# Turning the softmax maxima's parts two items later, and copying a unit's output bank one exponential earlier

## The chip, the cores and the metric

The kernel runs on one core of a Trainium2 chip. The metric is the device time of one execution in microseconds (us), the median over several executions. Three executions of the kernel before took 470.23 to 471.4 us, median 471.08 us.

## The reference

Four conditioned blocks are applied in a row to `x` of shape (2, 512, 128): a gated linear recurrence with 8-bit quantised inputs and ternary weights, an attention block with 16 heads of 8 features and an MLP, a masked two-way MLP with a feed-forward part, and a causal attention block with an MLP. The change touches the two attentions only. Cut to what matters:

```python
h = layernorm(x) * (1 + scale) + shift
qkv = (h @ w_qkv).reshape(B, N, 3, HEADS, hd)
q, k, v = (qkv[:, :, i].transpose(0, 2, 1, 3) for i in range(3))
s = einsum("bhqd,bhkd->bhqk", q, k) * hd ** -0.5      # layer 3: causal, -inf above the diagonal
o = einsum("bhqk,bhkd->bhqd", softmax(s), v)
x = x + gate * (o.transpose(0, 2, 1, 3).reshape(B, N, D) @ w_proj + b_proj)
```

Both attentions work on the 2 x 512 tokens of `x`; that of the last block has a causal mask.

## The kernel before, in words

Every engine runs its own list of instructions in the order written; semaphores tie the lists together. Nothing reorders the lists at run time, apart from weight loads that TensorE pulls ahead.

**A unit** is one batch entry and a group of four heads; an attention has 8 units. q and k are split into bf16 pieces, which lie in stacks of rows (`stacks`, a part of the tile `big`), so that one bf16 matmul with a contraction over 64 rows gives a score of nearly float32 accuracy.

**Maxima.** For each unit the scores are first computed with queries on the partitions (L1457; in the causal attention two small matmuls with `cmask`, L1454, put the mask in first) and VectorE takes the negated row maximum of a bank (L949). A unit has 16 such items in the full attention and 12 in the causal one, narrower there: (query tile, heads, width) with widths of 128, 256, 384 and 512.

**Parts.** When a unit's last maximum is there, GpSimd splits the maxima into three bf16 parts (L431 to L434, `max_parts`). The item "parts" then has TensorE turn them (L1425), VectorE copy them into `nmp` (L954), and SyncE issue a DMA (L329) that writes them as rows of the stack of q. So the maximum is subtracted by the score matmul itself.

**Slots.** The second computation of the scores has keys on the partitions. An attention runs through 64 slots s, eight for a unit u = s // 8: slot s is key tile kt = s // 2 % 4 and pair of heads p = s % 2. In a slot TensorE makes the scores of two heads (L1493), then the items that `schedule` has given to the slot, and in odd slots the product of exponentials and values of the key tile before (`probs_out`, L1471; in slot 8u+1 that of key tile 3 of unit u-1, in slot 8u+3 that of key tile 0 of unit u). ScalarE takes the exponential of each slot's scores (L1180). In the causal attention GpSimd then zeroes the block above the diagonal of each slot's exponentials (L443), and it does `max_parts` of unit u+1 between its work for slot 8u+2 and for slot 8u+3.

The score matmul of the first slot of a unit waits for that unit's DMA:

```python
if kt == 0 and p == 0:
    pe.wait_ge(sem(f"a{a}_mrow{u % 2}"), 16 * (u // 2 + 1))
if s >= 2:
    pe.wait_ge(sem(f"a{a}_p"), s - 1)
```

**The ring.** All items (maxima, parts, "out", and the turns and the projection at the end) share three PSUM banks in turn, so an item's TensorE part waits until the item three before it has been consumed. TensorE and VectorE walk the same list.

**The output bank.** The four products of a unit add up in PSUM bank 6. `unit_out(u - 1)` is ScalarE's copy of that bank (L1155). It waits for the product of key tile 3 of unit u-1, and the product of key tile 0 of unit u, in slot 8u+3, waits for it. The item "out" of slot 8u+5 turns the copy (L1430), and VectorE divides it by the row sums (L964, L965).

Of the kernel before, what the change touches and what calls it, by code (L numbers as in the profile page):

```python
# [57 lines left out]
def build(nc, x_in, out, wa_in, w0_in, w1_in, w2_in, w3_in, row0_in, rowa_in, rowg_in, col_in, mask_in, c_in, ident_in,  # L58
          cmask_in, inv_in, sel_in, fill_in):
    with ExitStack() as ctx:  # L60
# [5 lines left out]
        def sem(name):  # L66
            if name not in sems:
                sems[name] = ctx.enter_context(nc.semaphore(name))
            return sems[name]
# [152 lines left out]
        def max_steps(causal):  # L222

            steps = []
            for qt in range(TB):
                w = 128 * (qt + 1) if causal else S
                for hs in ([0, 2], [1, 3]) if 2 * w <= 512 else ([0], [1], [2], [3]):
                    steps.append((qt, hs, w))
            return steps

        START = {16: {1: ("q",), 3: ("k",), 5: ("v",), 6: ("q_high",), 8: ("k_high",), 9: ("low",)}, 12: {0: ("q_high", "k_high", "low")}}
        OUTSIDE = ("q", "k", "v", "q_high", "k_high", "low", "norm")
        LAG = 2
        EARLY = {52: "o_turn", 54: "proj", 60: "n_turn"}
        COPIED, MODULATED, NORMED = 54, 62, 57
        TURNS = [(n, b) for n, _, _ in SEQ for b in range(B) if b or n not in (1, 5)]
        MLP_NO = {n: i for i, n in enumerate(MLPS)}

# [3 lines left out]
        def schedule(n):  # L242
# [10 lines left out]
            def advance(to):  # L253
                nonlocal at
                while at < min(to, len(maxima)):
                    slots[-1] += [(item, 1) for item in START[n].get(at, ())]
                    slots[-1].append(maxima[at])
                    at += 1
                    if at > n and at % n == LAG:
                        slots[-1].append(("parts", at // n - 1))  # L260
# [17 lines left out]
        def ring_place(n_max, item):  # L278

            ring_items = [x for slot in schedule(n_max) for x in slot if x[0] not in OUTSIDE]  # L280
            return ring_items.index(item)
# [188 lines left out]
        def _(dve):  # L470
# [128 lines left out]
            def clip(i0, i1):  # L599

                def f():
                    for i in range(i0, i1):
                        _, w, at, n, _ = PARTS[i]
                        dve.wait_ge(sem("rounded"), i + 1)
                        v.tensor_scalar(w[:, at:at + n], w[:, at:at + n], MAGIC + 1.0, MAGIC - 1.0, ALU.min,
                                        ALU.max).then_inc(sem("clipped"), 1)
                return f
# [378 lines left out]
        def _(act):  # L986
# [65 lines left out]
            def table(func):  # L1052

                s_.activation(warm[:], ones[:, 0:1], func)
# [73 lines left out]
            def modulate(n, b, src, name, count):  # L1128

                l, k, _ = NORMS[n]  # L1130
                act.wait_ge(sem(name), count)
                if n == 0:
                    act.wait_ge(sem("gates"), 3)
                s_.activation(hT[:, b], src, ACT.Identity, bias=modc[:, l - 1, k, b:b + 1],  # L1134
                              scale=modc[:, l - 1, k + 1, b:b + 1]).then_inc(sem("n_hT"), 1)

            for n, kind, layer in SEQ:
                if kind == "att":
                    a, causal = (0, False) if layer == 1 else (1, True)
                    for b in range(B):  # L1140
                        modulate(n, b, bank[TURN_BANK], "n_T", TURNS.index((n, b)) + 1)
                        for qk in range(2):
                            i = 2 * b + qk
                            act.wait_ge(sem(f"a{a}_qk"), i + 1)
                            s_.copy(spl[:, qk, 0, b], bank[QK_BANKS[i]]).then_inc(sem(f"a{a}_hi"), 1)
                        for qk in range(2):
                            i = 2 * b + qk
                            act.wait_ge(sem(f"a{a}_r"), i + 1)
                            s_.copy(spl[:, qk, 1, b], resid[:, qk]).then_inc(sem(f"a{a}_mid"), 1)
                    def unit_out(u):  # L1150

                        act.wait_ge(sem(f"a{a}_pv"), TB * (u + 1))
                        if u >= 2:
                            act.wait_ge(sem(f"a{a}_otok"), u - 1)
                        s_.copy(oT[:, u % 2], bank[6]).then_inc(sem(f"a{a}_pvs"), 1)  # L1155

                    def turned_output(b):

                        r = ring_place(len(max_steps(causal)), ("o_turn", b))
                        act.wait_ge(sem(f"a{a}_ring"), r + 1)  # L1160
                        s_.copy(hT[:, b], bank[RING[r % len(RING)]]).then_inc(sem(f"a{a}_oTs"), 1)

                    e = 0
                    table(ACT.Exp)
                    for u in range(8):
                        for kt in range(TB):
                            q0 = 128 * kt if causal else 0
                            for p in range(2):
                                if kt == 1 and p == 1 and u >= 1:
                                    unit_out(u - 1)  # L1170
                                if e == COPIED:
                                    turned_output(0)
                                if e == MODULATED:
                                    r = ring_place(len(max_steps(causal)), ("n_turn", 0))
                                    modulate(n + 1, 0, bank[RING[r % len(RING)]], f"a{a}_ring", r + 1)
                                e += 1
                                act.wait_ge(sem(f"a{a}_sc"), e)
                                if TB * u + kt >= 2:
                                    act.wait_ge(sem(f"a{a}_pv"), TB * u + kt - 1)
                                s_.activation(P[:, kt % 2, 2 * p:2 * p + 2, q0:S], E[(e - 1) % 2][:, :, q0:S], ACT.Exp,  # L1180
                                              scale=SCALE).then_inc(sem(f"a{a}_p"), 1)
                    unit_out(7)
                    table(MLPS[n + 1]["func"])
                    turned_output(1)
                else:
                    m = MLPS[n]
                    for b in range(B):
                        if (n, b) in TURNS:
                            modulate(n, b, bank[b], "n_T", TURNS.index((n, b)) + 1)
                        for c in range(m["n"]):  # L1190
                            i = m["n"] * b + c
                            act.wait_ge(sem(f"n{n}_h"), i + 1)
                            s_.activation(hid[:, b, c], bank[2 + i % 4], m["func"],  # L1193
                                          bias=col[:, m["bias"] + c:m["bias"] + c + 1]).then_inc(sem(f"n{n}_hid"), 1)
                    if n + 1 in MLPS and MLPS[n + 1]["func"] != m["func"]:
                        table(MLPS[n + 1]["func"])
# [399 lines left out]
```

## Time and profile before

| what | value |
|---|---|
| median of three executions | 471.08 us (470.23 to 471.4) |
| the profiled execution's own time | 471.42 us |
| its span | 469.7 us |
| busy: TensorE, VectorE, ScalarE, GpSimd | 306.5, 309.3, 241.0, 134.5 us |
| full attention, from its first slot's scores | from about 196.4 us |
| causal attention, from its first slot's scores | from about 369.5 us |
| one unit's period, full attention | 12.37 us (227.05 to 239.42) |
| one unit's period, causal attention | 9.24 us (379.20 to 388.44) |

Times in the rows are microseconds from the start of the profiled execution's span. The chain that ended last is a walk back from the last instruction to what released each step. An engine with a name that ends in "ld" or "q" is TensorE's weight load or an engine's sequencer. The same tile can go by two names: E, the banks of the scores that are exponentiated, is `pe`; the ring's banks are `ps`; `scr` holds the exponentials and the copied output.

### The profile page before, as it was taken

The numbers are of one execution on the slowest core, as the hardware profiler recorded it, in microseconds if no ns is written. First come the engines' busy times: TensorE is split into PE (matmuls) and PEld (weight loads), VectorE is DVE, ScalarE is ACT, GpSimd is POOL, SyncE is SP. The second block draws the span as 40 slices with busy tenths as digits, with TensorE's granted clock in tenths as the row PEclk, the third lists the DMA queues.
The fourth block names the chain that finished last, engine by engine and source line by source line (L and its number), as shares of the span: only waits on it lengthen the run. The fifth ranks groups of instructions, "written<-read, shape, count | busy, mean of one in ns | idle before, by whom it ended". The sixth has DMA issues, their size and how long they took to land.

```text
span 469.7 us, 5838 instructions
## 1 busy us (share of the span) xinstructions
PE 306.5 (65%) x1953; PEld 147.6 (31%) x1954; DVE 309.3 (66%) x791; ACT 241.0 (51%) x422; POOL 134.5 (29%) x237
## 2 busy tenths in 40 slices
PE   0014854532064636788888887876767899899686
PEld 0002722421023422112222232554443444344264
DVE  0678788777868666978888862343476778876230
ACT  3267844663375323256676678434243366765542
POOL 0112119751344530000000004118330244444420
PEclk9999975555556777579999999999797599999899
DMA  7950052000000043100000000000027000000001
GB/s 244 418 225 0 1 134 47 1 0 0 1 1 1 0 134 89 48 1 3 1 3 2 3 2 1 0 1 0 0 59 202 11 5 3 3 3 5 2 0 45
DMA packets 12139, 19.96 MB, mean 42 GB/s; under 512 B 2599, under 2 KB 11051, under 8 KB 11435
## 3 DMA queue, kind: packets, MB, share of 16 engines
q1 hardware_dynamic: 12108, 19.59, 13.2%
q8 instruction: 15, 0.25, 0.2%
q14 instruction: 16, 0.12, 0.1%
HBM read 12.51 MB, written 0.52 MB: 28 GB/s over the span
## 4 chain that ended last, share of the span: by engine, by line
PE 40%; DVE 32%; ACT 12%; POOL 7%; issue 7%; DMA 1%; SPq 1%; DVEq 0%; ACTq 0%; POOLq 0%
DVE nm L949 11%; PE ps L1471 9%; PE ps L1457 5%; PE pe L1383 4%; PE ps L1524 4%; PE pe L1493 4%; POOL rstd L343 2%; PE ps L1430 2%; DVE st L527 2%; ACT scr L1067 2%; DVE xn L537 2%; PE ps L1254 1%; DMA big<-in_wa 1%; ACT junk L1059 1%; PE pe L1348 1%
## 5 line engine op out<-in xcount | busy, mean ns | idle before, releaser
L949 DVE TENSOR_REDUCE nm<-ps 128x1 f32<-128x512 f32 (+2 forms) x224 | 131.8, 646 | 30.6 <-PE ps L1457 29.6
L1180 ACT ACTIVATE scr<-pe 128x1024 f32<-128x1024 f32 (+3 forms) x128 | 107.5, 867 | 75.7 <-PE pe L1493 74.6
L1457 PE MATMUL ps<-big 64*128 64x512 bf16 (+3 forms) x256 | 70.8, 377 | 11.7 <-DVE nm L949 11.7
L1471 PE MATMUL ps<-scr 128*32 128x512 f32 (+3 forms) x512 | 60.3, 543 | 9.0 <-ACT scr L1155 7.5
L343 POOL TENSOR_TENSOR rstd<-var,half 128x4 f32<-128x4 f32 x26 | 28.5, 1098 | 102.2 <-DVE var L532 77.4
L1493 PE MATMUL pe<-big 64*128 64x512 bf16 (+3 forms) x256 | 49.9, 360 | 2.2 <-ACT scr L1180 1.6
L443 POOL TENSOR_SCALAR_AFFINE_SELECT scr<-scr 128x256 f32<-128x256 f32 x64 | 25.7, 407 | 38.5 <-ACT scr L1180 37.2
L431 POOL CAST nm<-nm 128x16 bf16<-128x16 f32 x16 | 3.1, 196 | 116.2 <-DVE nm L949 116.2
L1457 PEld LDWEIGHTS ps<-big 64*128 64x128 bf16 x256 | 20.5, 99 | 39.0 <-DVE nm L949 33.7
L1493 PEld LDWEIGHTS pe<-big 64*128 64x128 bf16 x256 | 13.5, 94 | 53.1 <-ACT scr L1180 30.1
L537 DVE TENSOR_SCALAR xn<-x_tok,mv,rstd 128x128 f32<-128x128 f32 x60 | 17.1, 347 | 15.8 <-POOL rstd L343 15.8
L1454 PE MATMUL ps<-cmask 64*128 64x128 bf16 (+1 forms) x192 | 25.0, 253 | 3.7 <-DVE nm L949 2.3
L1383 PE MATMUL pe<-hT,w 128*128 128x512 f32 x48 | 24.8, 641 | 3.5 <-ACT hT L1134 3.5
L1193 ACT ACTIVATE scr<-pe,col 128x512 f32<-128x512 f32 x24 | 16.3, 688 | 14.6 <-PE pe L1383 14.6
L1471 PEld LDWEIGHTS ps<-scr 128*32 128x32 f32 x512 | 10.6, 109 | 25.3 <-ACT scr L1180 9.7
L978 DVE TENSOR_TENSOR x_tok<-x_tok,ps 128x512 f32<-128x512 f32 x6 | 4.1, 688 | 21.6 <-PE ps L1524 21.5
L1254 PE MATMUL pe<-ident,xn 128*128 128x128 f32 x20 | 4.6, 373 | 20.6 <-ACT xn L1067 13.0
L1059 ACT ACTIVATE junk<-scr 128x128 f32<-128x128 f32 x24 | 7.1, 297 | 20.8 <-DVE scr L660 20.7
L1067 ACT ACTIVATE scr<-scr,magic,q 128x128 f32<-128x128 f32 x32 | 12.7, 480 | 9.5 <-DVE q L681 9.5
L1134 ACT ACTIVATE hT<-ps,modc 128x512 f32<-128x512 f32 x8 | 6.2, 776 | 20.4 <-PE ps L1254 20.3
L964 DVE RECIPROCAL rec<-ps 128x16 f32<-128x16 f32 x16 | 4.0, 252 | 18.8 <-PE ps L1430 18.8
L1454 PEld LDWEIGHTS ps<-cmask 64*128 64x128 bf16 x192 | 12.3, 98 | 11.6 <-DVE nm L949 7.2
(222 smaller groups left out, 582.8 us busy)
## 6 DMA issues: line engine op xcount, KB each, us to landing
big<-tern SPq DMA_DIRECT2D x48, 128.0 KB, 2.4
big<-in_wa SPq DMA_DIRECT2D x1, 2304.0 KB, 12.5
w<-in_w SPq DMA_DIRECT2D x2, 1152.0 KB, 19.3
big<-in_wa SPq DMA_DIRECT2D x1, 1344.0 KB, 6.2
big<-in_w SPq DMA_DIRECT2D x1, 1024.0 KB, 14.3
w<-in_w SPq DMA_DIRECT2D x1, 896.0 KB, 19.9
rowg<-in_rowg SPq DMA_DIRECT2D x1, 832.0 KB, 18.2
row<-in_row SPq DMA_DIRECT2D x1, 640.0 KB, 14.5
```

The source lines that it names most:

```text
L343: nc.gpsimd.tensor_tensor(dst, src, half[0:src.shape[0], 0:n], ALU.pow).then_inc(sem(done), 1)
L443: nc.gpsimd.affine_select(block_, block_, [[0, 2], [1, 128]], ALU.is_ge, 0.0, base=0, channel_multiplier=-1).then_inc(sem(f"a{a}_low"), 1)
L537: last = v.tensor_scalar(xn[:, t], x_tok[:, t], mv[:, t, 0:1], rstd[:, t:t + 1], ALU.subtract, ALU.mult)
L949: v.tensor_reduce(dst, src[:, 0:w * len(hs)].rearrange("p (h w) -> p h w", w=w), AX.X, ALU.max, negate=True).then_inc(sem(f"a{a}_max"), 1)
L1067: last = s_.activation(dst[:, t], src[:, t], ACT.Identity, bias=magic[:, 0:1], scale=q4[:, 3, m, t:t + 1])
L1180: s_.activation(P[:, kt % 2, 2 * p:2 * p + 2, q0:S], E[(e - 1) % 2][:, :, q0:S], ACT.Exp, scale=SCALE).then_inc(sem(f"a{a}_p"), 1)
L1383: t_.matmul(bank[2 + i % 4], m["w"][:, m["at"] + c * D:m["at"] + (c + 1) * D], hT[:, b], start=True, stop=True).then_inc(sem(f"n{n}_h"), 1)
L1454: t_.matmul(diagonal, cmask[row:row + 64, m], above.broadcast_to([64, len(hs), 128]), start=(m == 0), stop=False, skip_group_check=True)
L1457: last = t_.matmul(dst[:, k * wd:(k + 1) * wd], stack_of(a, 0, b, HG * g + h, qt * 128, (qt + 1) * 128), stack_of(a, 1, b, HG * g + h, 0, ...
L1471: last = t_.matmul(bank[6][32 * h:32 * h + 32, q0:S], V[b][:, kt, HG * g + h, :], P[:, kt % 2, h, q0:S], start=(kt == 0), stop=(kt == TB - 1),
L1493: last = t_.matmul(E[s % 2][:, j, q0:S], stack_of(a, 1, b, h, kt * 128, (kt + 1) * 128), stack_of(a, 0, b, h, q0, S), start=True, stop=True)
L1524: last = t_.matmul(bank[6 + b][:, i * D:(i + 1) * D], hid[:, b, c, i * D:(i + 1) * D], gated_w(n, b, c), start=(c == 0), stop=(c == m["n"] ...
```

## The change

Two numbers change. `LAG` says after which item of the next unit the item "parts" stands: behind the second of them before, behind the fourth after. And ScalarE's `unit_out(u - 1)` stands ahead of the unit's third exponential (slot 8u+2) instead of its fourth (slot 8u+3).

```diff
-        LAG = 2
+        LAG = 4
...
-                                if kt == 1 and p == 1 and u >= 1:
+                                if kt == 1 and p == 0 and u >= 1:
                                     unit_out(u - 1)
```

The items of the slots 8u+4 to 8u+7 become the following; "m0" to "m7" are the maxima of unit u+2, "parts" is that of unit u+1, and "out" (from u = 1 on) that of unit u-1.

```
                 slot 8u+4        slot 8u+5            slot 8u+6        slot 8u+7
full, before     m0 m1 parts      m2 m3 out            m4 m5            m6 m7
full, after      m0 m1            m2 m3 parts out      m4 m5            m6 m7
causal, before   m0 m1 parts      m2 out               m3 m4            m5
causal, after    m0 m1            m2 out               m3 parts m4      m5
```

Ahead of slot 0, the parts of unit 0 also move two maxima back. The parts of unit 7 stay in slot 53, in both attentions.

## Rows read from the trace of the kernel before

**Rows 1.** The page: span and TensorE's busy time, and the granted clock in 40 slices.

```profile
span 469.7 us, 5838 instructions
...
PEclk9999975555556777579999999999797599999899
```

**Rows 2.** The chain, causal attention, one unit: start us, us, what.

```profile
384.37 0.23 POOL nm L434
...
384.73 0.22 PE ps L1425
...
387.01 0.16 PE pe L1493 x2
...
387.64 3.15 DVE nm L949 x6
```

**Rows 3.** Timeline, causal attention, same unit: start us, us, engine, line, shapes [idle before].

```profile
376.57 0.21 DVE L954 COPY nmp<-ps 64x128 bf16<-64x128 bf16 x1
...
378.41 5.05 DVE L949 TENSOR_REDUCE nm<-ps 128x2 f32<-128x512 f32 x9 [0.69 <-PE ps L1457]
...
379.20 0.39 PE L1493 MATMUL pe<-big 64*128 64x512 bf16 x2
...
381.64 0.41 POOL L443 TENSOR_SCALAR_AFFINE_SELECT scr<-scr 128x256 f32<-128x256 f32 x1 [0.51 <-ACT scr L1180]
...
381.92 0.38 PE L1457 MATMUL ps<-big 64*128 64x512 bf16 x1
382.15 0.61 ACT L1155 COPY scr<-ps 128x512 f32<-128x512 f32 x1
...
382.90 1.07 PE L1471 MATMUL ps<-scr 128*32 128x512 f32 x8 [0.61 <-ACT scr L1155]
...
384.55 0.76 DVE L949 TENSOR_REDUCE nm<-ps 128x2 f32<-128x256 f32 x2 [1.08 <-PE ps L1457]
384.66 0.76 POOL L443 TENSOR_SCALAR_AFFINE_SELECT scr<-scr 128x256 f32<-128x256 f32 x2
```

**Rows 4.** Timeline, causal attention: TensorE in slots 8u+5 to 8(u+1).

```profile
384.88 0.28 PE L1493 MATMUL pe<-big 64*128 64x256 bf16 x2
...
385.57 0.65 PE L1430 MATMUL ps<-ident,scr 128*128 128x128 f32 x4
386.15 0.85 PE L1471 MATMUL ps<-scr 128*32 128x384 f32 x8
...
388.44 0.39 PE L1493 MATMUL pe<-big 64*128 64x512 bf16 x2
```

**Rows 5.** A stretch: us, busy (instructions) of PE, PEld, DVE, ACT, POOL, clock, DMA share, GB/s.

```profile
368.90:369.00 0.10, 0.00 (x1) 0.01 (x1) 0.10 (x2) 0.00 (x0) 0.00 (x0) 0.50 0.27 52
```

**Rows 6.** TensorE's waits at L1488, and the timeline ahead of the causal attention's first slot.

```profile
L1488 PEldq EVENT_SEMAPHORE  x2: 51/51/51, 196.3 to 369.3; - x2
...
367.28 0.22 DVE L954 COPY nmp<-ps 64x128 bf16<-64x128 bf16 x1 [0.84 <-PE ps L1425]
...
369.45 0.68 PE L1493 MATMUL pe<-big 64*128 64x512 bf16 x2
```

**Rows 7.** Timeline, causal attention, slots 52 and 53.

```profile
430.52 0.22 POOL L434 TENSOR_TENSOR nm<-nmr,nm 128x16 bf16<-128x16 f32 x1
...
431.07 0.24 PE L1425 MATMUL ps<-cmask,nm 128*64 128x128 bf16 x1
```

**Rows 8.** Timeline, full attention, one unit.

```profile
226.32 0.58 ACT L1155 COPY scr<-ps 128x512 f32<-128x512 f32 x1
...
227.05 1.07 PE L1471 MATMUL ps<-scr 128*32 128x512 f32 x8 [0.30 <-ACT scr L1155]
...
228.69 1.29 DVE L949 TENSOR_REDUCE nm<-ps 128x1 f32<-128x512 f32 x2 [0.59 <-PE ps L1457]
...
230.94 1.07 PE L1471 MATMUL ps<-scr 128*32 128x512 f32 x8
```

**Rows 9.** A long stretch of the causal attention, columns as in rows 5.

```profile
380.00:425.00 45.00, 40.50 (x454) 19.13 (x455) 34.14 (x74) 28.58 (x45) 19.74 (x59) 1.00 0.02 3
```

## The prediction

> **What bounds the kernel now.** I read the page first, then the chain, then the timeline of one unit of each attention, then the moments at which the rows of the maxima land. No engine bounds the whole: the chain changes hands between TensorE and VectorE several times a unit. So a unit's period is the sum of one round trip, and the question is what the two edits do to that round trip.
>
> In the causal attention the round trip before is this. VectorE takes nine maxima without a break, from 378.41 to 383.46 [rows 3]. GpSimd can then split them, done at 384.60, and 0.13 later TensorE turns the parts at 384.73 [rows 2]. Slot 8u+5's scores start at 384.88, "out" at 385.57, the product of key tile 1 at 386.15 [rows 4], its successor at 387.01, and VectorE's next run of nine at 387.64 [rows 2]. The next unit's first slot has its scores at 388.44 [rows 4], 9.24 after this unit's 379.20 [rows 3]. The wait for the DMA is nowhere in the chain. The reader should see why: the copy into `nmp` follows the turn closely, so it is over long ahead of slot 8(u+1). Unit 0 shows the shortest distance: copy over at 376.78, that slot's scores at 379.20 [rows 3], 2.4 later.
>
> In the full attention TensorE idles 0.30 ahead of the product of key tile 0, for ScalarE's copy [rows 8].
>
> **How long a landing takes.** The last packets of one such DMA move in the stretch that ends at 369.00 [rows 5], where the copy into `nmp` ended at 367.50 [rows 6]. TensorE's wait was over by 369.3 and the scores began at 369.45 [rows 6]. So from the copy's end to the released wait it is at least 1.45 and at most 1.80, and some 0.1 more to the scores. I take 1.7. The Trainium skill (DMA: Bandwidth & Descriptors, "Anatomy of one DMA — SWDGE (gpsimd) path") puts a DMA's fixed cost at about 2.0 us, most of it the receipt after the last byte. The trace agrees that there is a fixed cost of this size, and bounds it lower; by the page's figure each of the sums below for one landing would be some 0.3 longer.
>
> **The copy one exponential earlier, causal.** TensorE's product of key tile 0 starts at 382.90, after 0.61 of idleness for ScalarE's copy (382.15, 0.61 long) [rows 3]. In the new order the copy follows the second exponential directly. The third exponential (768 columns) takes about 0.7 of ScalarE, and it lay ahead of the copy at 382.15, so the copy now lies at about 381.45 to 382.06. The mask of slot 8u+1 is done at 382.05, and the maximum's product ahead of ours starts at 381.92 and holds TensorE about 0.31 [rows 3]. So our product starts at about 382.23, 0.67 earlier. The third exponential starts 0.5 later, but the fourth ends when it did; its first reader is the scores of slot 8u+5. Both moved instructions cost what they did.
>
> **The parts two maxima later, causal.** Off slot 8u+4 goes the wait for GpSimd. Slot 8u+4's two maxima reach VectorE 0.65 after the product's end, at 383.88 instead of 384.55, which is 0.67 earlier as well. Slot 8u+5's scores follow at 383.86 instead of 384.88, since the turn and the wait for it (0.35 together) are gone; "out" could start at 384.55, and the product of key tile 1 at 385.13. It also waits for the mask of slot 8u+3, which GpSimd does after the parts, at 384.66 as before, 0.41 long [rows 3]: 385.07 plus 0.1. So it starts at 385.15, 1.0 earlier than 386.15 [rows 4]. Slot 8u+6's first maximum reaches VectorE at 386.64, not 387.64.
>
> Now the parts' turn comes, behind this maximum. It is ready long before, so VectorE copies right after the maximum: 386.64 + 0.62 (5.05 over nine gives 0.56, a 512-wide one more) = 387.26, plus 0.21 is 387.47. Landed and read: 387.47 + 1.7 + 0.1 = 389.27. TensorE's scores of slot 8(u+1) would else stand at 388.44 - 1.0 + 0.2 (the turn) = 387.6. They wait about 1.65, and stand at 389.2 or so, 0.75 later than before. With the landing's bounds it is 0.55 to 0.95. Queued behind the waiting scores on TensorE are that slot's two maxima and all that follows; VectorE has only two maxima left to do (1.0) and then idles, and ScalarE, whose next exponential needs these scores, idles too. The new period is a closed loop, since everything up to the next copy hangs on these scores: 9.24 + 0.75 = 10.0. It holds for units 1 to 5, five periods: 3.75 (2.75 to 4.75).
>
> **Unit 0 and the prologue, causal.** In unit 0 there is no output to copy. Its third to last step is the maximum at 378.41 [rows 3]; some 0.2 earlier without the turn, then copy to 379.04, read at 380.84, against 379.20: 1.6 (1.4 to 1.8). Ahead of slot 0 the copy at 367.28 [rows 6] falls behind two 512-wide maxima, on a TensorE at half its clock: by my count of its work to about 368.4 to 368.6. Landed and read at 370.4 against 369.45 [rows 6]: 0.9 (0.5 to 1.0).
>
> **Tail, causal.** Parts of unit 7 stand in slot 53 as before. The product of key tile 0 gains its 0.67 there, but the parts are split only at 430.74 and turned at 431.07 [rows 7]; at most 0.33 less about 0.13 is to be had: -0.2. Unit 7's gain ends in the wait for GpSimd's normalisation: nothing.
>
> **Full attention.** The copy moves ahead of its exponential and the 0.30 of idleness goes [rows 8]. Against it, parts and "out" now both stand in slot 8u+5 behind four maxima. VectorE's first starts 0.57 after the product of key tile 0 ends (228.12, 228.69) [rows 8]; "out" takes the third maximum's bank, free at 0.57 + 2 x 0.62 + 0.69 = 2.50, and the product follows at 2.55 + 0.58 = 3.13; before it was 2.89 (from 227.05 to 230.94 start to start, less 1.0 for the product) [rows 8]. So +0.24 - 0.30 for each of five units: -0.3. The copy into `nmp` then ends about 3.3 after that same point, its landing at about 5.1, its reader at about 3.13 + 1.0 + 2.7 = 6.8: covered by 1.7, and without that cover a unit would pay as in the causal one. Prologue: +0.1 (0 to 0.4). In all -0.2 (-1.2 to +0.8).
>
> **Sum.** 3.75 + 1.6 + 0.9 - 0.2 - 0.2 = +5.85. The profiled execution's 471.42 becomes 477.3; it lies 0.34 above the median, so the forecast for the median is 471.08 + 5.85, rounded to 476.9. The case's own bounds give +3.0 to +8.2: 474 to 479.3.
>
> **Rivals.**
> 1. Faster: the landing is covered. If TensorE doesn't wait in slot 8(u+1), the period is set by VectorE's run: 386.64 + 5.05 + 0.21 = 391.9 against 383.46, that is 8.44, so 0.8 less, over five periods 4.0, and with 0.3 of the first unit, 0.2 of the tail and 0.2 above: 466.4. It decides at a landing of 1.0 or less from the copy to the scores for break-even, where packets alone take 1.45 [rows 5, 6]. Against it speaks every row; for it only that I may place the copy too late. Chance 0.1.
> 2. No change: the landing costs the unit about what the shorter path gives, the prologue's slack hides its part, and the full attention gives 1: within 1.4 us of 471.1. It needs the copy 0.7 earlier than worked out. Chance 0.06.
> 3. Clock: TensorE holds its full clock in 380 to 425 at 40.50 busy of 45.00 [rows 9], and ran at half in slices after it had been idle [rows 1]. With some 1.65 of idleness in each of six units its busy share falls to 0.8. If the granted clock falls after these waits, some 3 us of matmuls a unit at half speed add 1 to 1.5 each: 482 to 486. For it: slices at 5 and 7 before both attentions. Against it: the drops there follow longer idleness. Chance 0.14.
> 4. Forecast as worked out: 0.7.
>
> The range: 473 to 482 leaves out most of 1 and 3 and the best part of 2. A change under 0.3% (1.4 us) either way is about what a measurement of this kernel can't tell from none. Faster 0.1, within 0.3% 0.06, slower 0.84.
>
> **What would show each step.** In the causal attention: no idleness for L1155 ahead of the product of key tile 0; slot 8(u+1)'s scores idle for a DMA of `nmp`, about 1.6 each, six times and once ahead of slot 0; a period near 10.0; VectorE's run of nine broken behind the fourth or so. In the full attention a period within 0.3 of 12.37. Wrong it would be if VectorE's copy lands in time, if its place on VectorE is earlier than the maximum of slot 8u+6, or if TensorE's clock gives way.

## The result, and the profile after

The changed kernel takes 476.5 us (median of four executions, 473.46 to 479.93) against 471.12 (470.23 to 471.4): ratio 1.0115, 95% interval 1.0078 to 1.0153. So it is slower, as forecast, and within the range; the forecast was 476.9. The profiled execution is the fastest of the four, 473.46 us with a span of 471.7, only 2.0 above that of before. The sum below is made against that trace.

The page of the changed kernel: span, granted clock, and two groups of instructions (busy us, mean ns, idle before).

```profile
span 471.7 us, 5838 instructions
...
PEclk9999965565555767589999999999786699999999
...
L1493 PE MATMUL pe<-big 64*128 64x512 bf16 (+3 forms) x256 | 48.5, 359 | 9.8 <-DMA big<-nmp 7.3
L443 POOL TENSOR_SCALAR_AFFINE_SELECT scr<-scr 128x256 f32<-128x256 f32 x64 | 25.5, 408 | 45.8 <-ACT scr L1180 45.0
```

TensorE now stands idle ahead of the scores for the DMA of `nmp`, which it did nowhere before. The waits of the causal attention (366 to 440 us: who waited for whom, us in total, times, longest) say how often:

```profile
PE pe L1493 <- DMA big<-nmp: 6.7, 7, 1.3
```

Seven times: ahead of slot 0 (1.30 us) and of slots 8, 16, ... 48 (0.9 each). The chain of one causal unit, which answers to [rows 2, 4]:

```profile
387.57 0.22 DVE nmp L954
...
387.81 1.76 DMA big<-nmp
...
389.62 0.41 PE pe L1493 x2
...
392.70 0.99 PE ps L1471 x8
...
394.79 0.63 PE ps L1430 x4
395.42 0.81 PE ps L1471 x8
...
397.48 0.22 DVE nmp L954
...
397.71 1.75 DMA big<-nmp
```

The reader should see a closed loop: copy, landing, scores, and everything up to the next copy. It is 9.9 us long (387.57 to 397.48), where before the loop went through VectorE's nine maxima and GpSimd and took 9.24. The timeline, against [rows 3, 6]:

```profile
366.82 0.21 DVE L954 COPY nmp<-ps 64x128 bf16<-64x128 bf16 x1
...
368.98 0.61 PE L1493 MATMUL pe<-big 64*128 64x512 bf16 x2 [1.30 <-DMA big<-nmp]
...
379.71 0.39 PE L1493 MATMUL pe<-big 64*128 64x512 bf16 x2 [0.91 <-DMA big<-nmp]
...
381.96 0.59 ACT L1155 COPY scr<-ps 128x512 f32<-128x512 f32 x1
...
382.73 1.07 PE L1471 MATMUL ps<-scr 128*32 128x512 f32 x8
...
385.48 0.85 PE L1471 MATMUL ps<-scr 128*32 128x384 f32 x8
...
386.96 0.69 DVE L949 TENSOR_REDUCE nm<-ps 128x2 f32<-128x512 f32 x1 [0.75 <-PE ps L1457]
```

From the unit's first scores the product of key tile 0 starts 3.02 later (3.70 before), that of key tile 1 5.77 later (6.95 before), the first maximum of slot 8u+6 7.25 later (8.44 before). The path really is 1.2 shorter, and the wait takes it back and 0.7 more.

### The profile page after: what moved, and what is told of

It is laid out like the page before. It is cut to its first block, busy times and chain, and to the rows that moved or that the text cites. A ratio compares the mean times of both kernels' runs of the same rounds, so it can differ in the third digit from the quotient of the medians.

```text
span 471.7 us, 5838 instructions
## 1 busy us (share of the span) xinstructions
PE 309.0 (66%) x1953; PEld 148.6 (31%) x1954; DVE 309.2 (66%) x791; ACT 239.6 (51%) x422; POOL 134.2 (28%) x237
## 4 chain that ended last, share of the span: by engine, by line
PE 41%; DVE 29%; ACT 12%; POOL 7%; issue 6%; DMA 4%; SPq 1%; DVEq 0%; ACTq 0%; POOLq 0%
PE ps L1471 9%; DVE nm L949 8%; PE ps L1457 6%; PE pe L1493 4%; PE pe L1383 4%; PE ps L1524 4%; DMA big<-nmp 3%; POOL rstd L343 2%; PE ps L1430 2%; ACT scr L1180 2%; PE ps L1454 2%; DVE st L527 2%; ACT scr L1067 2%; DVE xn L537 2%; PE ps L1254 1%
## 5 line engine op out<-in xcount | busy, mean ns | idle before, releaser
L1180 ACT ACTIVATE scr<-pe 128x1024 f32<-128x1024 f32 (+3 forms) x128 | 105.2, 867 | 77.1 <-PE pe L1493 76.4
L1457 PE MATMUL ps<-big 64*128 64x512 bf16 (+3 forms) x256 | 72.5, 379 | 13.2 <-DVE nm L949 13.2
L1493 PE MATMUL pe<-big 64*128 64x512 bf16 (+3 forms) x256 | 48.5, 359 | 9.8 <-DMA big<-nmp 7.3
L1454 PE MATMUL ps<-cmask 64*128 64x128 bf16 (+1 forms) x192 | 26.5, 256 | 4.3 <-DVE nm L949 3.2
L537 DVE TENSOR_SCALAR xn<-x_tok,mv,rstd 128x128 f32<-128x128 f32 x60 | 17.1, 347 | 15.8 <-POOL rstd L343 15.8
L978 DVE TENSOR_TENSOR x_tok<-x_tok,ps 128x512 f32<-128x512 f32 x6 | 4.1, 688 | 21.8 <-PE ps L1524 21.7
L1254 PE MATMUL ps<-ident,scr 128*128 128x128 f32 x24 | 6.4, 431 | 14.3 <-ACT scr L1067 13.5
```

Of the source, the lines that this page charges most:

```text
L537: last = v.tensor_scalar(xn[:, t], x_tok[:, t], mv[:, t, 0:1], rstd[:, t:t + 1], ALU.subtract, ALU.mult)
L1454: t_.matmul(diagonal, cmask[row:row + 64, m], above.broadcast_to([64, len(hs), 128]), start=(m == 0), stop=False, skip_group_check=True)
L1457: last = t_.matmul(dst[:, k * wd:(k + 1) * wd], stack_of(a, 0, b, HG * g + h, qt * 128, (qt + 1) * 128), stack_of(a, 1, b, HG * g + h, 0, ...
L1493: last = t_.matmul(E[s % 2][:, j, q0:S], stack_of(a, 1, b, h, kt * 128, (kt + 1) * 128), stack_of(a, 0, b, h, q0, S), start=True, stop=True)
```

## The experiments

Times in the table are medians with the range of the executions, each with its ratio to the kernel before on the same chip. "Full" and "causal" are the periods of a unit in the trace, from one copy of the output bank to the next.

| kernel | us | ratio (95%) | full | causal |
|---|---|---|---|---|
| before | 471.1 to 471.7 (468.67 to 473.48) | | 12.37 | 9.23 |
| changed, again | 477.96 (474.56 to 479.33) | 1.0127 (1.0091 to 1.0163) | 12.28 | 9.92 |
| changed, third time | 477.82 (474.05 to 479.78) | 1.0125 (1.0078 to 1.0171) | 12.28 | 9.91 |
| LAG 4, late copy | 480.37 (479.68 to 480.64) | 1.0186 (1.0155 to 1.0217) | 12.65 | 10.55 |
| LAG 2, early copy | 468.23 (466.96 to 468.93) | 0.9925 (0.9897 to 0.9953) | 12.13 | 9.19 |
| LAG 4 full, 2 causal, early copy | 468.66 (467.47 to 470.25) | 0.9942 (0.9918 to 0.9966) | 12.28 | 9.19 |
| LAG 2 full, 4 causal, early copy | 475.5 (473.33 to 477.21) | 1.0081 (1.0054 to 1.0108) | 12.13 | 9.92 |
| LAG 2 full, 3 causal, early copy | 464.89 (464.83 to 465.32) | 0.9861 (0.9832 to 0.9889) | 12.13 | 8.54 |
| LAG 3 in both, early copy | 465.16 (463.57 to 466.66) | 0.9879 (0.9849 to 0.9909) | 12.28 | 8.54 |
| LAG 2 full, 3 causal, late copy | 470.81 (468.41 to 472.89) | 0.9989 (0.9965 to 1.0013) | 12.37 | 9.02 |
| before, one copy early | 471.12 (468.37 to 472.54) | 0.9991 (0.9971 to 1.001) | 12.37 | 9.23 |

"Early copy" is the second part of the change, ahead of the third exponential.

**The changed kernel again, twice.** No edit.

> The changed kernel once more, unchanged. Its four executions so far spread over 6.5 us (473.46 to 479.93), those of the kernel before over 1.2. Theory 1 (the wait for the DMA of nmp in the first slot of each causal unit is now on the path, and how long a landing takes differs between executions and chips): the spread of several us stays, median 473 to 480, and in the profile the period of a causal unit differs from 9.92 by what the landing differs from 1.8. Theory 2 (TensorE's granted clock falls in some executions): the causal period stays near 9.92, and a stretch at half clock shows where the time is. Theory 3 (a chance of the first four runs): median within 1 us of 473.5.

> The changed kernel once more, for another trace of it. Theory (its spread is how often TensorE's clock falls in the seven waits for the DMA, 1 to 1.5 us each): landings of 1.76 to 1.82 as before, every causal period 9.92 but those in which the clock fell, and their excess adds up to the distance of the execution from 472 of span. Rival: landings differ.

The spread stayed, with the median near 478. But it is not this kernel's own: the kernel before, with no such waits, spread over 3.9 to 4.6 us beside these kernels (468.67 to 473.48 in all), and LAG 4 with the late copy, which has all seven waits, over only 1.0 in its four executions. Landings did not differ: the chains of all three traces of this kernel have them at 1.75 to 1.82 us, so that in these traces theory 1 of the first of these does not explain the distances. The clock does differ. In the first repeat one unit took 11.4 instead of 9.92 (copies into `nmp` at 409.68 and 421.13). The stretches around it (us, busy by engine, clock, DMA share, GB/s):

```profile
410.00:411.00 1.00, 0.84 (x11) 0.16 (x8) 0.87 (x2) 0.07 (x1) 0.41 (x1) 1.00 0.00 0
411.00:412.00 1.00, 0.27 (x2) 0.12 (x4) 0.00 (x0) 0.00 (x0) 0.00 (x0) 0.89 0.09 16
412.00:413.00 1.00, 1.00 (x10) 0.52 (x7) 0.11 (x1) 0.64 (x1) 0.00 (x0) 0.50 0.00 0
...
415.00:416.00 1.00, 1.00 (x15) 0.47 (x13) 0.51 (x1) 1.00 (x3) 0.07 (x1) 0.90 0.00 0
```

TensorE idles in the wait for the landing, the granted clock goes from its 2.4 GHz level to 1.2 GHz at its end, and stays there for some four us. The unit pays 1.5. The second repeat and the first trace have no such fall in a unit; each of the kernels with LAG 4 and late copy, and with LAG 2 full and 4 causal, shows one, at 0.8 and 1.5 us. The five traces with LAG 4 in the causal attention have 35 such waits. The five ahead of slot 0 fell into a stretch at 1.2 GHz already, so it is three falls in 30 waits that began at 2.4 GHz.

That doesn't explain the spread in full. The first repeat is also 2.2 later than the profiled execution from the first attention on, before any item of the change; in the twelve traces of all kernels the full attention's first maximum starts anywhere between 174.93 and 176.90. And the traces with spans of 471.7, 472.3 and 475.6 say nothing of the executions at 479. The record has one number more for these, the mean granted clock of each execution. In nine of the fourteen it lies between 0.83 and 0.85: the four at 0.841 to 0.845 took 473.5 to 474.6 us, the five at 0.832 to 0.835 took 476.3 to 479.3. (The other five, at 0.932 to 0.939, took 477.3 to 479.9.) So among the nine the slower ones had the lower mean clock; in which stretch, and whether in the waits, stays open.

**LAG 4 alone.**

```diff
-        LAG = 2
+        LAG = 4
```

> LAG = 4 alone, the copy stays ahead of the fourth exponential. Theory 1 (the loop copy into nmp, landing, first slot's scores sets the causal period): the product of key tile 0 waits for the copy again, inside that loop, so the causal period grows beyond 9.92, to 10.3 to 10.6; the full attention pays 0.3 for the copy and 0.24 for the later out, 12.6 a unit; about 481 us. Rival (the copy doesn't matter where a wait stands later anyway): the causal period stays at 9.9 and the time at that of the changed kernel.

12.65 and 10.55: both as theory 1 had them; the total, 480.37, is close to its 481. With the wait in the chain, the copy of the output bank is in the loop too, and costs its 0.63 in full:

```profile
400.16 0.22 DVE nmp L954
...
400.40 1.77 DMA big<-nmp
...
405.29 0.49 ACT scr L1155
...
405.91 1.06 PE ps L1471 x8
...
410.71 0.22 DVE nmp L954
```

**The early copy alone.**

```diff
-                                if kt == 1 and p == 1 and u >= 1:
+                                if kt == 1 and p == 0 and u >= 1:
```

> The copy ahead of the third exponential alone, LAG = 2. Theory 1: in both attentions TensorE then waits for GpSimd's splitting of the maxima instead, whose start hangs on VectorE's last maximum and not on this product, so both periods stay (12.37 and 9.24 us), the landing stays covered, and the spread of the runs is under 1.5 us. What is left is the end of the causal attention, where the shorter wait of TensorE ahead of slot 60 may keep its clock up: 0 to 1.5 us. 469.5 to 471. Rival (the 0.30 and 0.61 of idleness were worth their length): 5 units at 0.3 and 5 at 0.6, 466.5.

Faster by 0.75%, more than theory 1 allowed, and with a spread of 2.0 us instead of under 1.5. In the causal attention the period stays (9.19 for 9.23), as GpSimd's splitting is now waited for. The parts' turn follows GpSimd's last instruction by 0.14, as it did before (384.60 to 384.73), and stands 5.5 after the unit's first scores, also as before:

```profile
402.23 0.22 POOL L434 TENSOR_TENSOR nm<-nmr,nm 128x16 bf16<-128x16 f32 x1
...
402.59 0.22 PE L1425 MATMUL ps<-cmask,nm 128*64 128x128 bf16 x1 [0.88 <-DVE nm L949]
```

The row names VectorE as the releaser. But before, the turn started at 384.73 while the same two maxima were still under way (384.55, 0.76 long), so it doesn't wait for them.

The end of the causal attention gave 1.7: from slot 48's scores to VectorE's last instruction it is 39.08 us for 40.83, a little over the 0 to 1.5 of theory 1. The rest is the full attention, where I was wrong: 12.13 for 12.37, 1.2 in all. Its chain, start and length:

```profile
226.59 2.49 DVE nm L949 x4
...
230.03 0.23 POOL nm L434
...
230.39 0.22 PE ps L1425
...
231.74 0.99 PE ps L1471 x8
```

GpSimd does bound the parts here. But its start, too, lies in the loop: the last four maxima begin after a product that begins after the parts of the unit before, so the loop as a whole shortened until VectorE and GpSimd closed it at 12.13. Treating GpSimd's start as fixed in time was the error. The rival's 0.6 a causal unit did not come, either.

**LAG 4 in one attention only.** Both with the early copy.

```diff
-        LAG = 2
+        LAG = {16: 4, 12: 2}
...
-                    if at > n and at % n == LAG:
+                    if at > n and at % n == LAG[n]:
```

> Both edits, but LAG = 4 in the full attention only (16 maxima a unit), 2 in the causal one (12). Theory 1: no landing is on the path, so the full attention keeps its 12.28 us a unit and its earlier start, the causal one its 9.24 a unit; 468 to 470 us, spread under 1.5 us. Rival (the spread comes from the other edit or from the full attention): spread of several us as in the changed kernel.

> The copy ahead of the third exponential everywhere, LAG = 2 in the full attention and 4 in the causal one. Theory 1: all of the loss is the causal attention's: full attention 12.13 us a unit, causal 9.92 with seven waits for the DMA, 0.7 below the changed kernel: 476.5 to 477.5, spread of 4 to 5 us since the clock falls in some of the waits. Rival (the full attention shares in the loss): 473 to 475.

The two add up within the intervals: against the early copy alone, LAG 4 costs 0.0017 of the time in the full attention and 0.0156 in the causal one, which makes 1.010 of the kernel before for both, where the changed kernel was measured at 1.0115 to 1.0127. LAG 4 costs the full attention 0.15 a unit and nothing that the medians tell from the early copy alone; nearly all that makes the kernel slow is in the causal one. Its seven waits are there with a full attention at its best, and gone in the other kernel:

```profile
PE pe L1493 <- DMA big<-nmp: 6.8, 7, 1.3
```

The kernel with LAG 4 in the causal attention came 1 us below my figure. The other spread over 2.8 us, where theory 1 said under 1.5.

**One maximum earlier.** `LAG = {16: 2, 12: 3}` with the early copy, then the same with the late one.

> The copy ahead of the third exponential everywhere, LAG = 2 in the full attention and 3 in the causal one: the parts stand in slot 8u+5 behind its only maximum, ahead of out. Theory 1 (what counts is whether the rows land ahead of slot 8(u+1)): the copy into nmp comes at about 6.1 after the unit's first scores, is landed at 7.9 to 8.0, and those scores could stand at 8.2, so nothing waits for the DMA; GpSimd's splitting is off the path as well. The period falls from 9.19 to 8.2 to 8.5, the time to 463 to 466. Rival (any LAG beyond 2 puts VectorE's copy into its run of maxima and costs): 9.2 to 9.9, 468 to 473.

> LAG = 2 in the full attention and 3 in the causal one, with the copy of the output bank back ahead of the fourth exponential. Theory 1 (once GpSimd's splitting is off the path, the product of key tile 0 sets the causal period, so the 0.67 that the copy costs it counts in full): 8.54 + 0.67, that is 9.2 a causal unit, 12.37 a full one; 470 to 471.5, no gain left. Rival (moving the parts gives the gain by itself): 8.5 a causal unit, 467.

This settles what sets the causal period. With LAG 3 the parts stand ahead of "out" in slot 8u+5 of the causal attention. From the trace of the first:

```profile
400.94 0.22 PE L1425 MATMUL ps<-cmask,nm 128*64 128x128 bf16 x1 [0.35 <-DVE nm L949]
...
401.35 0.20 DVE L954 COPY nmp<-ps 64x128 bf16<-64x128 bf16 x1
...
402.46 0.23 PE L1493 MATMUL pe<-big 64*128 64x128 bf16 x2
...
403.95 0.39 PE L1493 MATMUL pe<-big 64*128 64x512 bf16 x2
```

The rows are copied 2.4 before slot 8(u+1)'s scores, 0.5 more than they need, and those scores no longer idle for them (slot 0's alone do, 0.9 us). The period is 8.54, just above the 8.2 to 8.5 of theory 1, against 9.92 with the parts one maximum later. (Between the two places also lie "out", the product of key tile 1 and the scores of slot 8u+6.) This is the first rival's covered landing, reached not by a faster DMA but by an earlier copy. It beats both kernels: 464.89 us, ratio 0.9861, and its executions lie within 0.5 us. With the late copy the period is 9.02, where theory 1 had 9.2, and nothing is gained that the measurement can tell (0.9989). The copy costs 0.48 a unit here: behind the first unit neither the landing nor GpSimd is in the chain, but ScalarE's copy and the product of key tile 0 are:

```profile
401.86 0.49 ACT scr L1155
...
402.49 1.07 PE ps L1471 x8
```

The early copy alone gains 0.75%, the parts one maximum later alone nothing, the two together 1.4%.

**LAG 3 in both.** `LAG = 3`, early copy.

> As the kernel with LAG 2 and 3, but LAG = 3 in the full attention too: its slot 8u+5 holds m2, parts, m3, out. Theory 1: out takes the bank of the item three before it, which is m2 as with LAG = 4, so the full attention gives its 12.28 us a unit instead of 12.13, and the causal one stays at 8.54: 465.5 to 466.5. Rival (with the parts a maximum earlier than with LAG 4, out is earlier too): 12.13 or less, 464.9 or less.

12.28, as theory 1 has it: "out" follows the bank of the third maximum, whichever item stands between. The total, 465.16, is just under theory 1's range, and isn't told from that of the kernel with LAG 2 in the full attention.

**One copy early at the end.** The kernel before, but

```diff
-                                if kt == 1 and p == 1 and u >= 1:
+                                if kt == 1 and p == (0 if causal and u == 7 else 1) and u >= 1:
```

> The kernel before, with one copy moved: that of unit 6's output in the causal attention, ahead of the third exponential of unit 7 instead of the fourth. Theory (TensorE's long idleness ahead of slot 60, and its half clock after it, end with that one move): granted clock 1.00 in the stretch after slot 60, 1.5 us less, 469.6 to 470. Rival (the idleness there is waiting for GpSimd's normalisation anyway, the clock falls as before): no change, 471.3.

In the one execution that was traced the clock is at 1.00 in 440 to 442, and the end comes 1.54 sooner after slot 60 (from DVE L537 to the last DVE L978: 27.73 us before, 26.19 here). The stretch in the kernel before, then in this one:

```profile
440.00:442.00 2.00, 2.00 (x10) 1.24 (x9) 0.00 (x0) 1.02 (x3) 0.55 (x2) 0.51 0.04 8
```

```profile
440.00:442.00 2.00, 2.00 (x21) 0.85 (x19) 0.55 (x2) 1.27 (x2) 0.41 (x1) 1.00 0.03 8
```

The other traces bear this out. The granted clock falls in unit 7 in all three traces in which that copy is late (before, LAG 4 alone, LAG 3 with the late copy), and in none of the nine in which it is early. From slot 56's scores to the start of VectorE's last instruction the three take 31.59, 31.11 and 32.44 us, the nine 30.06 to 30.07.

The medians say otherwise: 0.9991 (0.9971 to 1.001). A saving of 1.5 us in every execution would be 0.9968, just outside. So in the traces the fall of the clock goes with the late copy; that the moved copy saves its 1.5 us in most executions isn't shown.

## Why the prediction was right

The way and the mechanism were right: the landing of the rows came onto the path of every causal unit, and cost more than the shorter path gave back. The number was hit more closely than its terms: as measured in the trace they add up to 3.1 us less, and the median lies above the trace for a reason that no trace shows.

**The landing.** It was put at 1.7 plus 0.1 to the scores, with 1.45 to 1.80 as bounds of the first. Measured from the end of the copy to the scores: 1.83 to 1.86 ahead of slots 8 to 48 (387.78 to 389.62) and 1.95 ahead of slot 0 (367.03 to 368.98). The value was at or just above the upper bound, the mechanism right: seven waits where seven were forecast. The waits were shorter than the 1.6 that was said: TensorE's matmuls idled 0.9 in each (its weight loads 1.4), and it was busy for 39.96 of the 45.00 us in 380 to 425, not for 0.8 of them, as rival 3 had it.

What the prediction calls the time that "packets alone take" isn't that. Of the landing whose copy ends at 397.68 and whose scores stand at 399.51, the packets move in one short stretch (columns as above, the last two are DMA share and GB/s):

```profile
397.70:398.90 1.20, 0.93 (x11) 0.24 (x11) 0.96 (x2) 0.16 (x1) 0.41 (x1) 1.00 0.00 0
398.90:399.15 0.25, 0.00 (x0) 0.00 (x0) 0.00 (x0) 0.00 (x0) 0.00 (x0) 1.00 0.34 66
399.15:399.50 0.35, 0.00 (x0) 0.00 (x0) 0.00 (x0) 0.00 (x0) 0.00 (x0) 1.00 0.00 0
```

So 1.2 us pass before the first packet, and some 0.4 behind the last. The section of the Trainium skill that the prediction cites (DMA: Bandwidth & Descriptors, "Anatomy of one DMA — SWDGE (gpsimd) path") puts most of the fixed cost behind the last byte. This DMA is issued by SyncE, and in the trace 1.2 of its 1.83 us lie ahead of the first packet; the measurement decides.

**The shorter path.** From a unit's first scores: product of key tile 0 at 3.03 forecast, 3.02 measured. Key tile 1 at 5.95, measured 5.77; the copy into `nmp` 8.06 after the unit's first scores, measured 7.86. Period 10.0 forecast, 9.92 measured: the path came out 0.2 shorter and the landing 0.05 longer than worked out.

**The step of unit 0** was mis-sized: 1.6 forecast, 0.98 measured (its first scores to the next unit's are 10.73 apart instead of 9.75). I let the turn's absence bring the maximum of slot 6 only 0.2 sooner; it came 0.9 sooner (8.05 instead of 8.96 after the first scores), in part because TensorE's clock rose earlier in this execution (0.58 against 0.50 in 370 to 375).

**The tail** was the largest miss: -0.2 forecast, -1.9 in the trace. From slot 48's scores to VectorE's last instruction it was 40.83 us (425.36 to 466.19) and is 38.94 (429.28 to 468.22):

```profile
429.28 0.39 PE L1493 MATMUL pe<-big 64*128 64x512 bf16 x2 [0.90 <-DMA big<-nmp]
...
468.22 0.69 DVE x_tok L978
```

I wrote that unit 7's gain ends in the wait for GpSimd, nothing more. That wait is as it was. But the idleness ahead of unit 7's product of key tile 0 fell from 0.94 to 0.23, TensorE stands idle behind it instead (1.01), and the clock, 0.66 over 440 to 445 before, is 1.00 after. About 1.5 of the 1.9 is that. The two stretches, before and then changed (the granted clock stands behind the five busy times):

```profile
440.00:445.00 5.00, 4.41 (x30) 1.72 (x29) 0.55 (x2) 2.14 (x5) 1.54 (x4) 0.66 0.02 3
```

```profile
440.00:445.00 5.00, 3.18 (x28) 1.47 (x30) 1.36 (x5) 3.70 (x7) 2.75 (x7) 1.00 0.02 3
```

**The full attention**: a period of 12.28 for the forecast 12.31 (+0.24 - 0.30). The whole came out at -0.9 (+0.24 up to slot 0, -1.1 from there to the end of the attention), where -0.2 was said. The five periods are 0.45 of it; in the first unit the clock was higher in this execution (0.64 for 0.55 in 200 to 205).

**The sum against the trace**: +0.2 - 1.1 + 0.1 (the MLPs) + 1.0 + 1.0 + 3.4 (five times 0.68) - 1.9, and 0.7 less from ahead of the attentions, where nothing changed: +2.0, the distance of the spans. The forecast of +5.85 was 3.1 above what the attentions show (+2.7). (Its lower bound of +3.0 is also 0.25 below what its terms' lower bounds add up to.) The median moved by 5.4 all the same, and by 6.7 and 6.1 in the repeats. That the number was hit is therefore in part luck: terms that were 3.1 too high met executions that take some 3 us longer than this trace. From the full attention's first scores to VectorE's last instruction the three traces of the changed kernel take 2.5, 4.2 and 2.5 us more than the trace of before; for each of the other kernels this distance is within 1.1 us of what its median shows, and only here is it 2.5 to 3.6 short. Falls of the clock in the waits, which I had as rival 3 with six at once, are a candidate and no more: these traces have none or one each, at 1.5 us.

**The first rival** didn't come, as argued: the copy at 7.86 plus a landing is far beyond the 8.4 at which the scores would else stand. With the parts one maximum earlier the landing was covered, and the period 8.54 for its 8.44.

## What to carry to other kernels

A hand-written slot for a step that ends in a DMA has a deadline: its reader's slot less the landing (here 1.85 us from the end of the copy). Going past it turns the whole unit into one loop through the DMA. A saving on that loop still counts in full (the early copy was worth 0.63 a unit there, 10.55 to 9.92), but the landing is paid in every unit. Here the best place was the last one ahead of the deadline: one maximum decided between 8.54 and 9.92 us a unit. Take two edits apart before judging either: one was worth 0.75%, the other cost 1.9%, and both together, with a smaller step of the second in the causal attention only, gained 1.4%.

## What the runs showed of the hardware that I had not expected

TensorE's granted clock can fall to its 1.2 GHz level behind a wait in which its matmuls idle for only 0.9 us and its weight loads for 1.4, in an otherwise busy stretch, but rarely: three times in 30 waits alike, at a cost of 0.8 to 1.5 us. In 380 to 425 of the changed kernel's first trace, with four such waits, it stayed at 1.00 throughout.

Executions of one program on one chip can lie 4 us apart without any such wait: the kernel before took 469.6 to 473.5 us on one chip and the changed one 474.1 to 479.8 on the same, while the kernel with LAG 2 and 3 and the early copy stayed within 0.5 us there. What makes the difference isn't shown.
